# Causal masking moved from TensorE (before the exponential) to GpSimd (after it), with the value product two units later

## The diff under test

The matmul that adds -1e30 and its two operands are dropped. On a diagonal unit GpSimd runs one `affine_select` on `p_sb`, behind VectorE's L712 on that unit and in the plan's order, that sets the 128x128 triangles of future keys to zero (one triangle in 4 of 10 diagonal units, two in 6). The multiplication by V waits for it, and follows 9 units after the score in place of 7. One transposition near the end is placed 1.5 steps later. Rotation steps 1 and 2 on GpSimd also wait for the earlier selects, which stand ahead of them in GpSimd's own queue. The places of the rotations stay.

```diff
-LAG = 7
+LAG = 9
...
-             [50.0]]
+             [51.5]]
...
-            pool.wait_ge(ident_ready, 1)
-            nc.gpsimd.tensor_copy(ident_bf[:], ident[:])
-            link(nc.gpsimd.memset(future[:], 0.0))
-            nc.gpsimd.affine_select(out=future[:], in_=future[:], compare_op=ALU.is_ge, fill=-1e30, base=0,
-                                    pattern=[[1, P]], channel_multiplier=-1).then_inc(ident_ready, 1)
...
                     if step in (1, 2):
+                        if done["cut"]:
+                            pool.wait_ge(future_cut, done["cut"])
...
+                elif kind == "score" and scores.index(it) in on_diagonal:
+                    u = scores.index(it)
+                    pool.wait_ge(zeros_masked, u + 1)
+                    row = p_sb[:, u % NP]
+                    diagonal = {"first": row[:, 0:P].unsqueeze(1),
+                                "outer": row.rearrange("p (a c) -> p a c", c=P)[:, 0:CT:CT - 1],
+                                "inner": row.rearrange("p (a c) -> p a c", a=2)[:, :, 0:P]}[units[it[2]][it[5]][1]]
+                    nc.gpsimd.affine_select(out=diagonal, in_=diagonal, compare_op=ALU.is_ge, fill=0.0, base=0,
+                                            pattern=[[0, diagonal.shape[1]], [1, P]],
+                                            channel_multiplier=-1).then_inc(future_cut, 1)
+                    done["cut"] += 1
...
-                                  start=col == 0, stop=not diag, skip_group_check=True)
-                    if diag:
...
-                        last = mm(blocks_in, ident_bf[:],
-                                  future[:].unsqueeze(1).to_broadcast([P, blocks_in.shape[1], P]), start=False,
-                                  skip_group_check=True)
+                                  start=col == 0, stop=True, skip_group_check=True)
...
                     pe.wait_ge(zeros_masked, u + 1)
+                    if diag:
+                        pe.wait_ge(future_cut, on_diagonal.index(u) + 1)
```

More of the change, by code:

```diff
@@ L167, in build @@
     units = {half: group_units(half) for half in range(HALVES)}
+    on_diagonal = [u for u, it in enumerate(scores) if units[it[2]][it[5]][1]]
     blocks = []
@@ L188, in build @@
         ident = sb("ident", [P, P])
-        ident_bf = sb("ident_bf", [P, P], BF16)
-        future = sb("future", [P, P], BF16)
         x_sb = sb("x_sb", [P, B * NT, P])
@@ L244, in build @@
         zeros_masked = sem("zeros_masked")
+        future_cut = sem("future_cut")
         pv_done = sem("pv_done")
@@ L497, in _ @@
             nc.gpsimd.tensor_scalar(w_ffn, w_ffn_i[:], DEQUANT, None, ALU.mult).then_inc(ffn_dequantised, 1)
-            done = {"rstd": 0, "scaled": 0, "hidden": 0}
+            done = {"cut": 0, "rstd": 0, "scaled": 0, "hidden": 0}
             for it in plan:
@@ L908, in _ @@
                     _, b, half, st, g, n, _ = it
-                    diag = units[half][n][1]
                     k, u = blocks.index((b, half, st)), scores.index(it)
-                    if u == 0:
-                        pe.wait_ge(ident_ready, 2)
                     pe.wait_ge(stacks_loaded[k], 16 * (3 + len(key_halves(k))))
```

## The computation

```python
q, k = apply_rope(q), apply_rope(k)
scores = einsum('bhsd,bhtd->bhst', q, k) / sqrt(8)
scores = scores * tril(ones)
scores = where(scores == 0.0, -inf, scores)
attn = softmax(scores)
x = layernorm(x + einsum('bhst,bhtd->bhsd', attn, v) @ wo.T)
h = silu(x @ wg.T) * (x @ wu.T)
out = layernorm(x + h @ wd.T)
```

## Where the time went without the edit

| | |
|---|---|
| time, median of 3 | 303.19 us |
| span of the profiled execution | 300.0 us |
| TensorE matmul busy | 239.2 us (80%) |
| VectorE busy | 234.0 us (78%) |
| ScalarE busy | 189.9 us (63%) |
| GpSimd busy | 104.6 us (35%) |
| L712 on VectorE, 288 units | 156.6 + 25.8 us, 681 and 680 ns each |
| chain that ended last | TensorE 36%, VectorE 34%, DMA 20% |
| pieces of that chain, DMA `ks<-stacks_dram` | 15.74 us from 59.15, 15.31 us from 158.87 |

### Its profile

One profiled execution on the slowest core, in us unless ns is written; L12 is line 12 of the kernel. 1 busy time (PEld: TensorE's weight loads), 2 busy tenths in 40 slices (PEclk: granted clock), 3 DMA queues, 4 the chain that ended last, 5 costly groups with the idle time before them and its releaser, 6 DMA issues.

```text
span 300.0 us, 5068 instructions
## 1 busy us (share of the span) xinstructions
PE 239.2 (80%) x1643; PEld 109.0 (36%) x1643; DVE 234.0 (78%) x460; ACT 189.9 (63%) x375; POOL 104.6 (35%) x106
## 2 busy tenths in 40 slices
PE   3730059894999869999999579999997999996583
PEld 2310024443244234444234235335633233262462
DVE  1799037876489996787999938996899989995655
ACT  2330047796498838969988538899586889953120
POOL 8872400058000335949970000148131433122101
PEclk9985555999599959999999979999999999999787
DMA  7613232121310000002421111111010000001001
GB/s 225 186 42 122 71 130 98 58 82 79 125 76 1 2 1 17 1 20 74 152 93 68 82 82 82 35 80 55 1 37 0 0 3 0 2 0 36 2 0 36
DMA packets 10746, 16.91 MB, mean 56 GB/s; under 512 B 736, under 2 KB 9312, under 8 KB 9568
## 3 DMA queue, kind: packets, MB, share of 16 engines
q1 hardware_dynamic: 10192, 16.32, 15.2%
q10 hardware_dynamic: 528, 0.26, 0.3%
HBM read 12.39 MB, written 4.19 MB: 55 GB/s over the span
## 4 chain that ended last, share of the span: by engine, by line
PE 36%; DVE 34%; DMA 20%; issue 3%; SPq 3%; ACT 3%; POOL 1%; POOLq 0%; DVEq 0%; ACTq 0%
DVE p_sb L712 21%; PE slot L871 18%; PE o_acc L871 11%; DMA ks<-stacks_dram 10%; DMA stacks_dram<-parts 9%; PE side L871 4%; DVE y L757 2%; ACT p_sb L598 1%; SPq L407 1%; DVE st L747 1%; DVE parts L465 1%; DMA w_qkv<-in_L_attn_qkv_dram 1%; DVE y L739 1%; DVE rot L452 1%; SPq L388 1%
## 5 line engine op out<-in xcount | busy, mean ns | idle before, releaser
L712 DVE SCALAR_TENSOR_TENSOR p_sb<-slot,p_sb 128x512 f32<-128x512 f32 x250 | 156.6, 681 | 37.0 <-ACT p_sb L598 36.6
L598 ACT ACTIVATE p_sb<-slot 128x512 f32<-128x512 f32 x250 | 136.8, 608 | 56.9 <-PE slot L871 55.4
L871 PE MATMUL slot<-qs,ks 72*128 72x512 bf16 (+3 forms) x335 | 89.2, 342 | 31.5 <-DMA ks<-stacks_dram 26.2
L871 PE MATMUL o_acc<-p_sb,vs 128*32 128x512 f32 (+3 forms) x768 | 82.0, 515 | 1.8 <-ACT o_sb L606 1.1
L871 PEld LDWEIGHTS slot<-qs,ks 72*128 72x128 bf16 x335 | 29.9, 100 | 95.9 <-DVE p_sb L712 45.0
L518 POOL TENSOR_TENSOR rstd<-ve,minus_half 128x4 f32<-128x4 f32 x6 | 6.1, 1025 | 89.8 <-DVE ve L752 89.8
L871 PE MATMUL slot<-future,ident_bf 128*128 128x256 bf16 (+1 forms) x139 | 36.6, 264 | 0.0
L871 PEld LDWEIGHTS o_acc<-p_sb,vs 128*32 128x32 f32 x768 | 17.1, 110 | 34.2 <-issue 18.4
L712 DVE SCALAR_TENSOR_TENSOR p_sb<-side,p_sb 128x512 f32<-128x512 f32 x38 | 25.8, 680 | 3.7 <-ACT p_sb L598 3.6
L598 ACT ACTIVATE p_sb<-side 128x512 f32<-128x512 f32 x38 | 23.1, 609 | 7.1 <-PE side L871 6.9
L871 PE MATMUL side<-qs,ks 72*128 72x512 bf16 (+3 forms) x49 | 15.5, 354 | 6.2 <-DMA ks<-stacks_dram 5.0
(11 more groups left out here) (131 smaller groups left out, 248.8 us busy)
## 6 DMA issues: line engine op xcount, KB each, us to landing
qs<-stacks_dram SPq DMA_DIRECT2D x24, 192.0 KB
ks<-stacks_dram SPq DMA_DIRECT2D x8, 576.0 KB
stacks_dram<-parts SPq DMA_DIRECT2D x24, 128.0 KB, 2.3
x_sb<-in_L_attn_x_dram SPq DMA_DIRECT2D x3, 256.0 KB, 6.9
out_dram<-y SPq DMA_DIRECT2D x3, 256.0 KB, 2.3
cos_sb<-in_cos_dram SPq DMA_DIRECT2D x1, 512.0 KB, 4.5
sin_sb<-in_sin_dram SPq DMA_DIRECT2D x1, 512.0 KB, 6.1
x_sb<-in_L_attn_x_dram ACTq DMA_DIRECT2D x1, 256.0 KB, 4.0
```

Source lines behind the costliest of these rows:

```text
L598: nc.scalar.activation(p_sb[:, u % NP], home(it), ACT.Exp, scale=SCORE_SCALE).then_inc(exp_done, 1)
L712: nc.vector.scalar_tensor_tensor(out=e, in0=home(it), scalar=0.0, in1=e, op0=ALU.not_equal, op1=ALU.mult).then_inc(zeros_masked, 1)
L871: return nc.tensor.matmul(o, lhsT, rhs, start=start, stop=stop, **kw)
```

## Forecast, written ahead of the run

Attention was taken as paced by VectorE wherever its queue is full, by TensorE where gates and projections fall between units, with two stages ending in loads. Sum: 303.2 - 4 + 6.5, about 306 us; predicted 305.5 us, between 297.5 and 312 us.

## Timing with the edit

New time over old: 1.0428, so slower.

The changed kernel takes 320.69 us (median of 5, 314.22 to 325.55) against 303.23 us before (median of 5): a ratio of 1.0428, 95% interval 1.0326 to 1.0531, slower. Executions come in a fast and a slow state, and the ratio, worth about 13 us, compares fast ones alone (314.22 and 315.99 us of the changed kernel), while the median of 320.69 us and the profiled execution (325.32 us) are slow ones.

What follows compares the result with a forecast made beforehand.

Steps and rivals of the forecast that it cites:

- the direction: Whole kernel: slower than 303.2 us, chance 0.49, against 0.32 for faster and 0.19 for within half a per cent.
- the first step: 135 to 155 us: one diagonal run's selects queue between GpSimd's rotations and a norm; TensorE waits, 6 to 7 us lost.
- The price of the selects: GpSimd, diagonal units: one triangle 292 ns, two 430 ns; with the gap a run of ten costs 4 to 5 us.
- the next load starts later by just as much: Load following the crowded diagonal run: starts later by the same 6 to 7 us as lost in the wait.
- This term of the sum: Loss at the diagonal run among rotations and a norm, 135 to 155 us: 6.5 us added to the time.
- all other diagonal runs have room on GpSimd: Diagonal runs outside the crowded one at 135 to 155 us: GpSimd has room for their selects; no loss counted.
- a gain of 4 us from the dropped matmuls: Where TensorE sets the pace: some 30 of 160 dropped matmuls, about half of 250 ns each, save 4 us.
- The range: Whole kernel: time between 297.5 and 312 us around the predicted 305.5 us.

## Looking back

### Why the prediction was right on the way and wrong on the size

**The main cause.** The kernel became slower by a ratio of 1.0428, about 13 us (medians 303.23 and 320.69 us), because the selects share GpSimd's in-order queue with the rotation of the last chunk of queries and keys, and the value products wait for them. Neither is too much alone: with the rotations whole and the selects left out the kernel took 304.02 us (ratio to before 0.9999); with all 160 selects and the last chunk's rotations cut to 32 of 512 columns (and the last norm moved behind the last selects) it took 303.51 us (ratio 1.0021); with both whole and that norm moved in the same way, 319.99 us.

**Right: the direction and the first step.** The prediction said that the selects of one run of ten diagonal units would queue among rotations and a norm, that the lag of nine units would not cover it, and that 6 to 7 us would be lost there. TensorE's waits for that run are 3.82, 2.25 and 0.16 us, 6.23 us in all. The last select was to come some 10 us after VectorE is done with its unit; it ended at 153.5 us, 9.9 us after that (by counting units, VectorE's work on this one is the first of four in the row of 142.90 us below, and ended at 143.6 us). The price of the selects was right too: 296 ns measured for one triangle (292 used), 409 ns for two (430 estimated).

**Wrong: that the next load starts later by just as much.** It starts at 172.36 us instead of 158.87 us, 13.5 us later. This term of the sum, set at 6.5 us, was mis-sized by 7 us: the wait was priced alone, with no change of TensorE's clock behind it. With 13.5 us in its place, and nothing for the gain below, the sum is 303.2 + 13.5 = 316.7 us, which lies inside the measured 314.22 to 325.55 us. In the stretch of waits the granted clock fell to 0.50 (1.2 GHz), came back to 1.00 from 150 to 152 us, and was 0.50 again from 155 to 180 us, though from 155 us on TensorE was busy for all of the time. A group of value products took 1.94 us in place of 1.06 us. Groups of four units, whose products start at 156.45 and 160.14 us, are then 3.7 us apart. VectorE alone needs 4 x 0.6 = 2.4 us for four units, since four of its multiplications, 0.68 us each, take 2.47 us in all when they follow each other:

```profile
142.90 2.47 DVE L720 SCALAR_TENSOR_TENSOR p_sb<-slot,p_sb 128x512 f32<-128x512 f32 x4
```

By this reading, which is an estimate, five groups between 153.7 and 172.4 us at 1.3 us each are 6.5 of the missing 7 us: at half clock TensorE, not VectorE, was the slowest engine. With only its last norm moved the changed kernel shows the same (waits of 3.83 and 2.20 us, clock 0.50 from 150 to 165 us, load at 173.59 us). The half clock was read from the trace and not tried apart from the wait that comes before it.

**Wrong: that all other diagonal runs have room on GpSimd.** At the very end a norm of 3.15 us stands among the last ten selects, and the last value products waited 4.35 us for it. With that norm behind the selects the wait was 1.44 us; the time did not show it (319.99 us, with executions from 314.89 to 324.79 us, against 314.22 to 325.55 us). And the run after the crowded one had room only because the rotations stood before it: with the rotations put behind the crowded run, its successor's selects came too late instead: TensorE waited 4.17 us for them, and the kernel took 312.74 us. From 135 to 155 us GpSimd had been busy for 18.75 of 20 us before, and the ten selects are another 3.6 us. GpSimd was short of time for the whole stretch, not badly ordered in one place.

**Wrong: a gain of 4 us from the dropped matmuls.** With the matmuls dropped, no selects and the old lag the kernel took 302.64 us against 302.99 us (ratio 1.0023, 0.9972 to 1.0075): no gain. I counted half of some 250 ns for each of 30 matmuls. The trace of the kernel before has them start much closer to what follows:

```profile
265.65 0.22 PE L871 MATMUL slot<-future,ident_bf 128*128 128x128 bf16 x1
265.70 0.38 PE L871 MATMUL side<-qs,ks 72*128 72x512 bf16 x1
...
267.58 0.27 PE L871 MATMUL slot<-future,ident_bf 128*128 128x256 bf16 x1
267.69 0.38 PE L871 MATMUL slot<-qs,ks 72*128 72x384 bf16 x2
```

From start to start a mask of 128 columns takes 0.05 us and one of 256 columns 0.11 us, where the busy times are 0.22 and 0.27 us. The Trainium skill, Perfetto Trace Analysis, in its opening note, calls matmul busy time a bad metric for judging how close a kernel is to roofline, because matmuls are pipelined; these rows agree that they overlap. So by my estimate 30 masks could free 30 x 0.09 = 2.7 us at most. Why not even that came through is read from the trace and not shown by a run: with the matmuls dropped TensorE was 0.4 us less busy between 100 and 130 us and 1.1 us between 130 and 160 us, the load behind the second stage still started at 159.87 us (158.87 before), and while that load was awaited the granted clock was lower, 0.83 from 160 to 190 us in place of 0.94.

**The range.** Its upper end of 312 us held the wait alone with some margin; a wait with a half clock behind it was not in it.

**A rival that fell.** GpSimd beside VectorE could have slowed VectorE's work on the same buffers. The multiplication took 681 ns before and 683 ns after, with GpSimd's busy share up from 35% to 50%. The Trainium skill, GPSIMD Engine Reference, section Key points, expects contention with VectorE instructions in a two-port mode or with two SBUF inputs; this one reads one operand from PSUM and one from SBUF, and the two times agree that it loses nothing.

**Open.** How the loss divides between the wait and the half clock has no run of its own. Behind the late load the profiled execution of the changed kernel lost another 9.9 us, the last wait of 4.35 us among them; the one with the last norm moved lost 1.4 us there, and what made the rest is not shown. Neither is the cause of the scatter of the changed kernel (314.22 to 325.55 us, with mean clocks from 0.852 to 0.808, the longest at the lowest).

### What to carry to other kernels

Before work is moved to an idle engine, look at its busy share in the stretch where the work will stand, not over the span: GpSimd was 35% busy in all and 94% busy from 135 to 155 us, and a run of ten selects that cost under 4 us there cost 13.5 us by the time the next load started. If the receiving engine works through one order, ask also what stands ahead of each piece, and who waits in order for it. Price a short matmul by the distance from its start to the next one's, not by its busy time.

### What the runs showed of the hardware

In the changed kernel the clock granted to TensorE fell to half within the stretch of waits (0.60 from 145 to 150 us), was 1.00 from 150 to 152 us, and was then at half for some 25 us (0.50 in each 5 us from 155 to 180 us, 0.69 from 180 to 185 us, then 1.00), with the engine busy for all of the time from 155 to 185 us. With the last norm moved it came back sooner: 0.58 from 145 to 150 us, 0.50 from 150 to 165 us, 0.53 from 165 to 170 us, then 1.00. With the rotations moved behind the crowded run, a wait of 4.17 us was followed by a shorter stretch: 0.50 from 160 to 165 us, 0.62 from 165 to 170 us, 1.00 from 170 to 175 us. With the rotations cut short and waits for selects of at most 0.50 us, it stayed at 1.00 from 140 to 165 us.
